# Layer one's sums of exponentials: heads three and four as pairs of 2048 columns on VectorE, heads one and two on Pool

## The chip, the core and the metric

The kernel runs on one core of a Trainium2 chip. The core has a matrix engine (TensorE, PE in the profile), VectorE (DVE), ScalarE (ACT), GpSimd (Pool, POOL) and a queue that issues DMAs (SyncE, SP). The engines run their own instruction streams and wait for one another by semaphores. The metric is the time of one execution in microseconds (us) of device time.

## The reference, cut to what matters

Four layers run one after the other. Layer one (the code calls it `layer0`) takes eight images of 256 channels and 32 x 32 positions. After norms and a small gating network it computes attention twice: eight heads of 32 channels, and two big heads of 128 channels.

```
scores = jnp.einsum('bhqd,bhkd->bhqk', qh, kh) / math.sqrt(hd)
probs = jax.nn.softmax(scores, axis=-1)
standard_out = jnp.einsum('bhqk,bhkd->bhqd', probs, vh)
...
for wqm, wkm, wvm in ((wq0, wk0, wv0), (wq1, wk1, wv1)):
    ...
    sc = jnp.einsum('bqd,bkd->bqk', qm, km) / math.sqrt(qm.shape[-1])
    parts.append(jnp.einsum('bqk,bkd->bqd', jax.nn.softmax(sc, axis=-1), vm))
```

A softmax needs the maximum of each row of scores, the exponentials, and their sum over the 1024 keys. Two feed-forward products, a norm and a residual close the layer. Layers two to four (another attention, a covariance stage and a third attention) are not touched.

## The kernel before, in words

The scores are computed transposed: 128 keys lie on the partitions and 1024 queries along the columns. So a head has NT = 8 key tiles, and one tile of exponentials is 128 x 1024 in fp32. The eight heads are worked on in two groups of four, `heads[0]` and `heads[1]`; `steps` runs over the eight key tiles of group one and then over those of group two. After them come the two big heads.

In a step TensorE computes, for each of the four heads j, a tile of scores (`group_scores`). Between them it computes plain scores of heads that come later, from which only the maxima are wanted: in group one the tiles of group two (four per step), in group two those of the big heads (mostly two per step, behind the heads j = 1 and j = 3). Behind j = 1 and j = 3 it also multiplies half of the last step's exponentials with the values (`group_pv`). Every result goes to one of three PSUM slots in turn (`main`, dealt out by `slot_jobs`), and a slot is filled again only when the job before in it has been drained: a score by ScalarE's exponential, a maximum's scores by VectorE's reduction. TensorE works strictly in order, so one slot that is not free stops it.

ScalarE writes each exponential into `probs` (`pr`), a ring of 8 tiles, two steps deep (`exp`, line 582). An exponential may overwrite its place only when the product with the values and the addition of the tile that lay there are done. VectorE takes the maxima (`maximum`, line 1021).

The sums over the key tiles: for each head, tiles 0 to 6 are added into `sums` (`acc[:, j]`), one 128 x 1024 addition for each tile from 1 on, the first adding tile 0 and tile 1. Tile 7 is added by TensorE in `group_den`, which multiplies both with ones. Who adds is decided by `by_pool`: Pool takes heads one and two for all tiles, and head three up to tile 5 (`POOL_TILES = 6`); VectorE takes head three's tile 6 and head four. That is 17 additions of Pool (`add`, line 497) and 7 of VectorE (`group_add`, line 1035) in a group. VectorE makes its addition for the step before behind its second maximum of a step (the loop index j = 1; the second one, if there are two, at j = 3). The big heads' sums are all Pool's.

The order on each engine is that of its program; nothing is planned by a scheduler. Semaphores `added_pool` and `added_vector` count the additions.

## Time and profile before

| what | value |
|---|---|
| median of 3 runs | 4012.71 us (4006.64 to 4013.43) |
| profiled execution, and its span | 4015.09 us, 4013.4 us |
| TensorE busy | 3450.9 us (86%) |
| VectorE busy | 2596.3 us (65%) |
| Pool busy | 1634.7 us (41%) |
| ScalarE busy | 1416.7 us (35%) |
| additions of Pool in layer one, `sums` and `probs` | 320 in 845.0 us, mean 2641 ns |
| additions of VectorE in layer one, `sums` and `probs` | 96 in 231.0 us, mean 2406 ns |
| granted TensorE clock, mean of the span | 0.939 |

Shares are of the whole span, over four layers with different limits; layer one fills about the first 2500 us. A busy matrix engine is not one at its peak, since the ends of matmuls are modelled. "Idle before, releaser" in a row is how long the engine stood still ahead of the instruction and which line's work ended that. Rows are from the fourth image, which begins at 1053.25 us with its first exponential; the images repeat one another closely.

### The profile page before, as it was taken

The numbers are of one execution on the slowest core, as the hardware profiler recorded it, in microseconds if no ns is written. First come the engines' busy times: TensorE is split into PE (matmuls) and PEld (weight loads), VectorE is DVE, ScalarE is ACT, GpSimd is POOL, SyncE is SP. The second block draws the span as 40 slices with busy tenths as digits, with TensorE's granted clock in tenths as the row PEclk, the third lists the DMA queues.
The fourth block names the chain that finished last, engine by engine and source line by source line (L and its number), as shares of the span: only waits on it lengthen the run. The fifth ranks groups of instructions, "written<-read, shape, count | busy, mean of one in ns | idle before, by whom it ended". The sixth has DMA issues, their size and how long they took to land. (4 is left out here: it accounts for less than half of the span.)

```text
span 4013.4 us, 40186 instructions
## 1 busy us (share of the span) xinstructions
PE 3450.9 (86%) x13616; PEld 2022.4 (50%) x13616; DVE 2596.3 (65%) x2238; ACT 1416.7 (35%) x1487; POOL 1634.7 (41%) x685
## 2 busy tenths in 40 slices
PE   5889889899899889889899896999999699387876
PEld 2444444444444444444444443777777588265654
DVE  2766856766766866866866853677777533466766
ACT  1352442352352352352452442222222121244443
POOL 1553553453453453553553562333333200234335
PEclk8999999999999999999999997999999799598988
DMA  2111111211211211111111111000000200201000
GB/s 82 43 43 47 49 43 43 53 43 43 53 43 43 53 43 43 53 43 45 51 43 48 37 43 43 11 31 31 21 21 32 97 3 1 111 21 39 24 31 32
DMA packets 50076, 168.34 MB, mean 42 GB/s; under 512 B 9056, under 2 KB 10080, under 8 KB 49632
## 3 DMA queue, kind: packets, MB, share of 16 engines
q1 hardware_dynamic: 47712, 157.56, 12.7%
q0 software_dynamic: 2176, 8.39, 0.5%
q8 instruction: 104, 1.70, 0.2%
q14 instruction: 84, 0.69, 0.1%
HBM read 48.21 MB, written 33.55 MB: 20 GB/s over the span
## 5 line engine op out<-in xcount | busy, mean ns | idle before, releaser
L1021 DVE TENSOR_REDUCE l_mcol<-l_slot 128x1 f32<-128x1024 f32 x640 | 765.5, 1219 | 380.1 <-PE l_slot L722 368.9
L497 POOL TENSOR_TENSOR l_sums<-l_sums,l_probs 128x1024 f32<-128x1024 f32 x320 | 845.0, 2641 | 177.2 <-ACT l_probs L582 156.2
L722 PE MATMUL l_slot<-l_stack 96*128 96x512 f32 (+2 forms) x2304 | 776.2, 458 | 110.8 <-DVE l_mcol L1021 45.2
L582 ACT ACTIVATE l_probs<-l_slot 128x1024 f32<-128x1024 f32 x640 | 637.5, 1024 | 615.3 <-PE l_slot L722 302.6
L722 PEld LDWEIGHTS l_slot<-l_stack 96*128 96x128 f32 (+2 forms) x2304 | 412.2, 200 | 562.1 <-ACT l_probs L582 216.3
L817 PE MATMUL l_out<-l_probs,l_v 128*32 128x512 f32 x2048 | 282.2, 627 | 0.0
L858 PE MATMUL l_out<-l_probs,l_v 128*128 128x512 f32 x512 | 249.0, 612 | 28.9 <-ACT l_probs L582 28.9
L497 POOL TENSOR_TENSOR l_sums<-l_probs 128x1024 f32<-128x1024 f32 x64 | 152.4, 2381 | 275.0 <-ACT l_probs L582 264.8
L849 PE MATMUL l_slot<-l_stack 128*128 128x512 f32 x768 | 259.5, 446 | 0.0
L1035 DVE TENSOR_TENSOR l_sums<-l_sums,l_probs 128x1024 f32<-128x1024 f32 x96 | 231.0, 2406 | 2.2 <-POOL l_sums L497 2.2
L504 POOL TENSOR_TENSOR l_qm_km<-l_qm_km,l_combined 128x1024 fp32r<-128x1024 f32 x32 | 75.4, 2355 | 340.2 <-ACT l_combined L629 340.2
L2144 POOL TENSOR_TENSOR l_sum<-l_sum,l_probs 128x1024 f32<-128x1024 f32 x48 | 121.5, 2531 | 211.6 <-ACT l_probs_hi L2203 211.6
L1256 POOL TENSOR_TENSOR l_acc<-l_acc,l_probs 128x1024 f32<-128x1024 f32 x48 | 135.4, 2820 | 149.5 <-ACT l_probs L1318 149.5
L849 PEld LDWEIGHTS l_slot<-l_stack 128*128 128x128 f32 x768 | 143.4, 192 | 94.1 <-issue 67.5
L476 POOL TENSOR_TENSOR l_small<-l_small,l_minus_half 128x2 f32<-128x2 f32 x24 | 16.9, 704 | 405.9 <-DVE l_small L179 405.9
L1501 DVE TENSOR_TENSOR l_probs_lo<-l_probs,l_probs_hi 128x1024 fp32r<-128x1024 f32 x64 | 163.5, 2555 | 2.2
L2371 DVE TENSOR_TENSOR l_probs_lo<-l_probs,l_probs_hi 128x1024 fp32r<-128x1024 f32 x64 | 112.2, 1755 | 74.2 <-ACT l_probs_hi L2203 74.1
L1318 ACT ACTIVATE l_probs<-l_slot 128x1024 f32<-128x1024 f32 x64 | 65.7, 1026 | 266.5 <-PE l_slot L1395 231.7
L858 PEld LDWEIGHTS l_out<-l_probs,l_v 128*128 128x128 f32 x512 | 97.6, 192 | 109.9 <-issue 65.5
L762 PE MATMUL l_slot<-l_w,l_sh 128*128 128x512 f32 x256 | 123.0, 614 | 16.7 <-DVEq L1016 14.2
L1351 PE MATMUL l_out<-l_probs_hi,l_v_hi 128*128 128x512 f32 x256 | 106.4, 416 | 27.1 <-DVE l_probs_lo L1501 27.1
L2246 PE MATMUL l_out<-l_probs_hi,l_v_hi 128*128 128x512 f32 x256 | 112.4, 439 | 18.2 <-DVE l_probs_lo L2371 12.4
(274 smaller groups left out, 6071.5 us busy)
## 6 DMA issues: line engine op xcount, KB each, us to landing
l_stack<-l_probs SPq DMA_DIRECT2D x384, 128.0 KB, 2.6
l_x<-x SPq DMA_DIRECT2D x32, 1024.0 KB, 4.9
l_stack<-l_combined SPq DMA_DIRECT2D x16, 1024.0 KB, 6.5
l_stack<-l_qm_km SPq DMA_DIRECT2D x16, 1024.0 KB, 8.0
l_combined<-x SPq DMA_DIRECT2D x8, 1024.0 KB, 5.9
x<-l_qm_km SPq DMA_DIRECT2D x8, 1024.0 KB, 4.0
x<-l_res SPq DMA_DIRECT2D x8, 1024.0 KB, 4.0
x<-l_x SPq DMA_DIRECT2D x8, 1024.0 KB, 4.1
```

The source lines that it names most:

```text
L497: pool.tensor_tensor(dst, dst if t > 1 else pr[:, tile_at[hd, 0] % RING], pr[:, tile_at[hd, t] % RING], ALU.add)\
L582: act.activation(pr[:, e % RING], slots.tile(f"s_{hd}_{t}")[:], ACT.Exp, scale=scale).then_inc(exped.sem, 1)
L722: mm = pe.matmul(out, l, r[:, h * HALF:(h + 1) * HALF], start=i == 0, stop=i == len(left) - 1)
L762: mm = pe.matmul(slots.tile(job)[:, i * 2 * C:(i + 1) * 2 * C], sh[:, c, t * P:(t + 1) * P], wv[:, c], start=c == 0, stop=c == CK - 1)
L817: mm = pe.matmul(po[j * HD:(j + 1) * HD, h * HALF:(h + 1) * HALF], v[:, t, at:at + HD], pr[:, tile_at[heads[g][j], t] % RING, h * HALF:(h ...
L849: pe.matmul(out, keys[i][:, t * P:(t + 1) * P], queries[l][:, cols], start=k == 0, stop=False)
L858: mm = pe.matmul(out, v[:, t, C + b * P:C + (b + 1) * P], p_, start=t == 0, stop=t == NT - 1)
L1021: dve.tensor_reduce(mcol[:, i, t:t + 1], slots.tile(job)[:], AX.X, ALU.max).then_inc(slots.free_sem(job), 1)
L1035: dve.tensor_tensor(acc[:, j], acc[:, j] if t > 1 else pr[:, tile_at[hd, 0] % RING], pr[:, tile_at[hd, t] % RING], ALU.add)\
L1256: pool.tensor_tensor(acc[:], pr[:, 0] if t == 1 else acc[:], pr[:, t % RING], ALU.add).then_inc(added.sem, 1)
L1501: dve.tensor_tensor(plo[:, t % SPLITS], pr[:, t % RING], phi[:, t % SPLITS].bitcast(F32), ALU.subtract).then_inc(split.sem, 1)
L2144: pool.tensor_tensor(acc[:], pr[:, 0] if t == 1 else acc[:], pr[:, t % RING], ALU.add).then_inc(added.sem, 1)
```

## The change

Pool now adds heads one and two only, 12 additions in a group. VectorE adds heads three and four together: their tiles lie side by side in `probs` and in `sums`, so one instruction covers 2 x 1024 = 2048 columns, 6 of them in a group. The pair for the step before is issued behind the second maximum of a step (j = 1), and in key tile two, where it is the first pair, at j = 0. `pair_added` counts these, `added` counts Pool's, and the exponentials and `group_den` wait for the one that covers their heads.

```
-    POOL_TILES = 6
-
     def by_pool(hd, t):
-        return hd in bigs or any(hd in group[0:2] or (hd == group[2] and t < POOL_TILES) for group in heads)
+        return hd in bigs or any(hd in group[:HG // 2] for group in heads)
...
+    pool_adds = [(hd, t) for hd, t in tiles if t and by_pool(hd, t) and not summed_by_pe(hd, t)]
+    pair_adds = [(g, t) for g, t in steps if 0 < t < NT - 1]
...
+                    elif by_pool(*before):
+                        act.wait_ge(added.sem, added.at(n, added_at[before]))
                     else:
-                        taken = added[added_by[before]]
-                        act.wait_ge(taken.sem, taken.at(n, added_at[before]))
+                        act.wait_ge(pair_added.sem, pair_added.at(n, pair_added_at[int(before[0] in heads[1]), before[1]]))
...
+            def pair_add(n, g, t):
+
+                dve.wait_ge(exped.sem, exped.at(n, tile_at[heads[g][HG - 1], t] + 1))
+                k = pair_added_at[g, t]
                 if k > 1:
-                    dve.wait_ge(added[1].sem, added[1].at(n, k - 1))
-                dve.tensor_tensor(acc[:, j], acc[:, j] if t > 1 else pr[:, tile_at[hd, 0] % RING], pr[:, tile_at[hd, t] % RING], ALU.add)\
-                   .then_inc(added[1].sem, 1)
+                    dve.wait_ge(pair_added.sem, pair_added.at(n, k - 1))
+                two = acc[:, HG // 2:HG]
+                first, new = (tile_at[heads[g][HG // 2], i] % RING for i in (0, t))
+                dve.tensor_tensor(two, two if t > 1 else pr[:, first:first + HG // 2], pr[:, new:new + HG // 2], ALU.add)\
+                   .then_inc(pair_added.sem, 1)
...
-                        if k and j % 2:
-                            prev_g, prev_t = steps[k - 1]
-                            own = [i for i in range(HG) if (heads[prev_g][i], prev_t) in adds[1]]
-                            if j // 2 < len(own):
-                                group_add(n, prev_g, own[j // 2], prev_t)
+                        if t > 1 and j == (0 if t == 2 else 1):
+                            pair_add(n, g, t - 1)
```

VectorE before, at key tile two of group one (L1021 is a maximum read from a PSUM slot, L1035 the addition, the other rows wait or count):

```order
L1021 TENSOR_REDUCE l0_mcol<-l0_slot0 128x1
L97 REGISTER_ALU
L1021 TENSOR_REDUCE l0_mcol<-l0_slot2 128x1
L1028 ISA
L1035 TENSOR_TENSOR l0_sums<-l0_probs 128x1024
L97 REGISTER_ALU
L1021 TENSOR_REDUCE l0_mcol<-l0_slot2 128x1
```

The same place on VectorE in the changed kernel (L1020 is the maximum, L1030 the addition of the pair):

```order
L1020 TENSOR_REDUCE l0_mcol<-l0_slot0 128x1
L1024 ISA
L1030 TENSOR_TENSOR l0_sums<-l0_probs 128x2048
L97 REGISTER_ALU
L1020 TENSOR_REDUCE l0_mcol<-l0_slot2 128x1
L97 REGISTER_ALU
L1020 TENSOR_REDUCE l0_mcol<-l0_slot2 128x1
```

The addition moved ahead of the step's second maximum and covers twice the columns; the second and the third maximum use the same slot 2 in both. In the later key tiles it stays behind the second maximum.

Pool before, at its first additions of a group (L497 is an addition; with one source name it adds tile 0 and tile 1, with two it adds on to the sums):

```order
L497 TENSOR_TENSOR l0_sums<-l0_probs 128x1024
L493 REGISTER_ALU
L496 ISA
L497 TENSOR_TENSOR l0_sums<-l0_probs 128x1024
L493 REGISTER_ALU
L496 REGISTER_ALU
L497 TENSOR_TENSOR l0_sums<-l0_probs 128x1024
L493 REGISTER_ALU
L496 REGISTER_ALU
L497 TENSOR_TENSOR l0_sums<-l0_sums,l0_probs 128x1024
```

And Pool in the changed kernel, at the same place (L496 is the addition now):

```order
L496 TENSOR_TENSOR l0_sums<-l0_probs 128x1024
L492 REGISTER_ALU
L495 ISA
L496 TENSOR_TENSOR l0_sums<-l0_probs 128x1024
L492 REGISTER_ALU
L495 REGISTER_ALU
L496 TENSOR_TENSOR l0_sums<-l0_sums,l0_probs 128x1024
```

Head three's addition is gone from each step, and key tile two's first addition follows key tile one's second directly.

## Rows read from the trace of the kernel before

**Rows 1.** Busy time by stage, groups one and two; window, length, busy (count), clock.
```profile
1053.20:1115.90 62.70, 56.49 (x254) 26.52 (x254) 53.44 (x40) 33.73 (x37) 44.67 (x17) 0.95 0.03 10
1115.90:1173.10 57.20, 53.54 (x275) 22.62 (x276) 35.18 (x24) 34.36 (x37) 45.56 (x17) 0.91 0.16 64
```

**Rows 2.** The two adding lines; duration in ns, least, median and most.
```profile
L1035 DVE TENSOR_TENSOR l_sums<-l_sums,l_probs x96: 1207/2674/3429, 174.7 to 2371.4; 128x1024 f32<-128x1024 f32 x96
...
L497 POOL TENSOR_TENSOR l_sums<-l_sums,l_probs x320: 2339/2389/3410, 165.7 to 2433.5; 128x1024 f32<-128x1024 f32 x160
```

**Rows 3.** Timeline, group one's steps four to six; start, us, engine, line, operation.
```profile
1086.96 3.11 DVE L1035 TENSOR_TENSOR l_sums<-l_sums,l_probs 128x1024 f32<-128x1024 f32 x1
...
1091.26 2.74 PE L722 MATMUL l_slot<-l_stack 97*128 97x512 f32 x8 [0.79 <-DVE l_mcol L1021]
...
1092.19 1.02 ACT L582 ACTIVATE l_probs<-l_slot 128x1024 f32<-128x1024 f32 x1 [2.55 <-PE l_slot L722]
...
1094.82 2.38 POOL L497 TENSOR_TENSOR l_sums<-l_sums,l_probs 128x1024 f32<-128x1024 f32 x1
...
1095.18 3.11 DVE L1035 TENSOR_TENSOR l_sums<-l_sums,l_probs 128x1024 f32<-128x1024 f32 x1
...
1097.28 3.22 POOL L497 TENSOR_TENSOR l_sums<-l_sums,l_probs 128x1024 f32<-128x1024 f32 x1
```

**Rows 4.** Timeline, VectorE's two-column operation, beside Pool's additions and alone.
```profile
904.16 2.23 DVE L182 TENSOR_TENSOR l_small<-l_small,l_vec 128x2 f32<-128x2 f32 x1 [0.97 <-POOL l_small L476]
...
1294.98 0.16 DVE L182 TENSOR_TENSOR l_small<-l_small,l_vec 128x2 f32<-128x2 f32 x1 [0.89 <-POOL l_small L476]
```

**Rows 5.** Timeline, group one from Pool's first addition to key tile two.
```profile
1061.69 1.03 ACT L582 ACTIVATE l_probs<-l_slot 128x1024 f32<-128x1024 f32 x1 [0.55 <-PE l_slot L722]
...
1062.79 2.38 POOL L497 TENSOR_TENSOR l_sums<-l_probs 128x1024 f32<-128x1024 f32 x1 [10.29 <-ACT l_probs L582]
...
1068.85 1.94 ACT L582 ACTIVATE l_probs<-l_slot 128x1024 f32<-128x1024 f32 x2 [1.70 <-PE l_slot L722]
1069.16 1.23 DVE L1021 TENSOR_REDUCE l_mcol<-l_slot 128x1 f32<-128x1024 f32 x1 [0.90 <-PE l_slot L722]
...
1071.69 1.67 PE L722 MATMUL l_slot<-l_stack 97*128 97x512 f32 x6
...
1072.54 2.14 ACT L582 ACTIVATE l_probs<-l_slot 128x1024 f32<-128x1024 f32 x2 [1.47 <-POOL l_sums L497]
...
1075.28 1.44 PE L722 MATMUL l_slot<-l_stack 97*128 97x512 f32 x5
```

**Rows 6.** Timeline of group two, by engine: TensorE, VectorE, Pool.
```profile
1125.58 1.06 PE L817 MATMUL l_out<-l_probs,l_v 128*32 128x512 f32 x8
...
1130.79 1.06 PE L817 MATMUL l_out<-l_probs,l_v 128*32 128x512 f32 x8
...
1138.15 2.30 DVE L1035 TENSOR_TENSOR l_sums<-l_sums,l_probs 128x1024 f32<-128x1024 f32 x1
...
1143.56 2.70 DVE L1035 TENSOR_TENSOR l_sums<-l_sums,l_probs 128x1024 f32<-128x1024 f32 x1
...
1166.31 1.22 DVE L1021 TENSOR_REDUCE l_mcol<-l_slot 128x1 f32<-128x1024 f32 x1 [2.70 <-PE l_slot L722]
...
1126.28 7.30 POOL L497 TENSOR_TENSOR l_sums<-l_probs 128x1024 f32<-128x1024 f32 x3 [17.56 <-ACT l_probs L582]
1133.66 39.49 POOL L497 TENSOR_TENSOR l_sums<-l_sums,l_probs 128x1024 f32<-128x1024 f32 x14
```

**Rows 7.** TensorE's waits ahead of a slower clock, and stages with their clock (0.50).
```profile
1155.38 0.38 PE L796 MATMUL l_slot<-l_cst,l_mcol 128*8 128x128 f32 x1 [1.20 <-ACT l_probs L582]
...
1195.63 3.56 PE L858 MATMUL l_out<-l_probs,l_v 128*128 128x512 f32 x4 [4.13 <-ACT l_probs L582]
...
1154.90:1165.20 10.30, 9.25 (x28) 3.69 (x29) 5.33 (x4) 3.54 (x5) 9.99 (x5) 0.50 0.00 0
...
1195.90:1199.30 3.40, 3.40 (x5) 1.36 (x5) 3.10 (x9) 0.59 (x1) 3.16 (x2) 0.50 0.00 0
```

More of the change, by code:

```diff
@@ L231, in layer0 @@
     ROW_BIG1 = 4
-    POOL_TILES = 6
     def by_pool(hd, t):
-        return hd in bigs or any(hd in group[0:2] or (hd == group[2] and t < POOL_TILES) for group in heads)
+        return hd in bigs or any(hd in group[:HG // 2] for group in heads)
     def summed_by_pe(hd, t):
         return hd not in bigs and t == NT - 1
-    added_by = {tile: 0 if by_pool(*tile) else 1 for tile in tiles}
-    adds = [[tile for tile in tiles if tile[1] and added_by[tile] == e and not summed_by_pe(*tile)] for e in range(2)]
-    added_at = {(hd, t): adds[added_by[hd, t]].index((hd, max(t, 1))) + 1 for hd, t in tiles if not summed_by_pe(hd, t)}
+    pool_adds = [(hd, t) for hd, t in tiles if t and by_pool(hd, t) and not summed_by_pe(hd, t)]
+    pair_adds = [(g, t) for g, t in steps if 0 < t < NT - 1]
+    added_at = {(hd, t): pool_adds.index((hd, max(t, 1))) + 1 for hd, t in tiles if by_pool(hd, t) and not summed_by_pe(hd, t)}
+    pair_added_at = {(g, t): pair_adds.index((g, max(t, 1))) + 1 for g, t in steps if t < NT - 1}
     front = ["stat_pre", "stat_norm", "c1", "c2", "c3", "q0", "k0", "q1", "v0", "v1"]
@@ L374, in layer0 @@
         pv_done = sig("pv_done", (G + BIG) * NT)
-        added = [sig("added_pool", len(adds[0])), sig("added_vector", len(adds[1]))]
+        added = sig("added", len(pool_adds))
+        pair_added = sig("pair_added", len(pair_adds))
         inverted = sig("inverted", G + BIG)
@@ L514, in entry @@
                     for j in range(HG):
-                        if (heads[g][j], t) in adds[0]:
+                        if (heads[g][j], t) in pool_adds:
                             add(n, heads[g][j], t, acc[:, j])
@@ L527, in entry @@
                 if follows:
-                    pool.wait_ge(added[0].sem, added[0].at(n, len(adds[0])))
+                    pool.wait_ge(added.sem, added.at(n, len(pool_adds)))
                     ones_in_stack(n + 1)
@@ L826, in group_den @@
                 slots.wait_free(pe, n, job)
-                for e in range(2):
-                    last = [tile for tile in adds[e] if tile[0] in heads[g]][-1]
-                    pe.wait_ge(added[e].sem, added[e].at(n, added_at[last]))
+                pe.wait_ge(added.sem, added.at(n, added_at[heads[g][HG // 2 - 1], NT - 2]))
+                pe.wait_ge(pair_added.sem, pair_added.at(n, pair_added_at[g, NT - 2]))
                 pe.wait_ge(exped.sem, exped.at(n, tile_at[heads[g][HG - 1], NT - 1] + 1))
@@ L1021, in maximum @@
                 dve.tensor_reduce(mcol[:, i, t:t + 1], slots.tile(job)[:], AX.X, ALU.max).then_inc(slots.free_sem(job), 1)
-            def group_add(n, g, j, t):
-                hd = heads[g][j]
-                if (hd, t) not in adds[1]:
-                    return
-                dve.wait_ge(exped.sem, exped.at(n, tile_at[hd, t] + 1))
-                if t > 1 and (hd, t - 1) in adds[0]:
-                    dve.wait_ge(added[0].sem, added[0].at(n, added_at[hd, t - 1]))
-                k = added_at[hd, t]
-                if k > 1:
-                    dve.wait_ge(added[1].sem, added[1].at(n, k - 1))
-                dve.tensor_tensor(acc[:, j], acc[:, j] if t > 1 else pr[:, tile_at[hd, 0] % RING], pr[:, tile_at[hd, t] % RING], ALU.add)\
-                   .then_inc(added[1].sem, 1)
+            def pair_add(n, g, t):
+                dve.wait_ge(exped.sem, exped.at(n, tile_at[heads[g][HG - 1], t] + 1))
+                k = pair_added_at[g, t]
+                if k > 1:
+                    dve.wait_ge(pair_added.sem, pair_added.at(n, k - 1))
[3 more added lines that the diff above has]
+                   .then_inc(pair_added.sem, 1)
             def normalize(n, d, job):
```

8 lines of the change are left out of this document (4 added, 4 removed).

## The prediction

> **What bounds the kernel now.** I read the profile in four steps. First the busy time by stage of one of the eight images of layer one. An image takes 301 us, and the change touches two stages of it: group one (heads one to four of the first half, 62.7 us) and group two (57.2 us). TensorE is busy for 56.5 of the 62.7 us and 53.5 of the 57.2 us, VectorE for 53.4 and 35.2, Pool for 44.7 and 45.6 [rows 1]. No engine is full, so the bound has to be a loop between them.
>
> Second, the two adding lines. The same VectorE addition of 1024 columns took 1207 ns at best and 3429 ns at worst; Pool's took 2389 ns in the middle and 3410 at worst [rows 2]. One step of group one shows why [rows 3]. VectorE's addition is issued at 1095.18, while a Pool addition runs from 1094.82 to 1097.20. VectorE's ends at 1098.29, 1.09 us behind Pool's end. Pool's next begins at 1097.28 and takes 3.22 instead of 2.38, so it waited 0.84 us for VectorE. The two never add at the same time; whoever waits goes next. Even a two-column operation pays: 0.16 us alone, 2.23 us while Pool adds [rows 4]. The Trainium skill says so too (GPSIMD Engine Reference, Specifications): GpSimd's way into SBUF is shared with VectorE instructions that have two SBUF inputs. The trace agrees (1.2 against 3.4 us).
>
> Third, what the addition holds up. In group one VectorE's addition ends at 1090.07 (1086.96 + 3.11) and the next is issued at 1095.18: 5.11 us for four maxima and the scores between them, then 3.11 us for the addition; 8.22 us a step. TensorE waits for a maximum there (0.79 us before 1091.26). So group one is bound by the loop "VectorE addition, two maxima, scores, two maxima", whose length is 5.11 us plus the addition with its wait [rows 3].
>
> Fourth, group two. TensorE alone needs 5.21 us a step there (1125.58 to 1130.79). VectorE's addition ends at 1140.45 and the next is issued at 1143.56, so its loop is 3.11 us plus the addition. But Pool adds without a pause from 1126.28 to 1173.15 (1133.66 + 39.49), 17 additions between VectorE's, and the last steps wait for it [rows 6].
>
> **The change, part by part.** Per group, Pool goes from 17 additions to 12, and VectorE from 7 of 1024 columns to 6 of 2048; there are 16 groups. Arithmetic and semaphores otherwise stay.
>
> *Price of 2048 columns.* The trace has none. Two operands of 2 columns cost 0.16 us [rows 4] and of 1024 columns 1.207 us [rows 2], so 1.05 us per 1024 columns: 2.26 us alone, and 1.09 + 1.05 = 2.14 us behind Pool's end. Bounds: 2.14 us and, as two instructions, 2.41 us. I take 2.15 us after a wait and 2.26 us alone. By the Trainium skill (VectorE: DVE Perf Modes, the section on the TRN2 errata) a fp32 addition costs (columns + 151) / 0.96 ns, an estimate of 2.29 us here; 96 instructions by 0.03 us would add 3 us at most.
>
> *Steady steps of group one.* Let VectorE's addition end at 0. Head one's exponential starts at 2.12 (1092.19 - 1090.07) and takes 1.02; Pool starts 0.07 us behind an exponential when it is free (1061.69 + 1.03 to 1062.79 [rows 5]) and takes 2.38, so it is done at 5.59. VectorE issues its pair at 5.11, waits 0.48, and ends at 5.59 + 2.15 = 7.74. Before 8.22: 0.48 us gained per step. Three gaps are of this kind (between the additions of key tiles two, three, four and five): -1.4 us. The wait is bounded by 0 and 2.38 us, so the step by 7.37 and 9.64 us.
>
> *Key tile two of group one.* Here the pair moves ahead of the second maximum. Pool, with only two additions in the step before (2.38 us each, 0.07 between), is idle by 1067.7. Head one's exponential ends at 1069.87 (1068.85 + 1.02), so Pool adds from 1069.94 to 1072.32. The first maximum ends at 1070.39 (1069.16 + 1.23), the pair is issued 0.08 us ahead of that, waits for 1072.32, and ends at 1074.47. Only then does the second maximum run, to 1075.6. TensorE fills the third maximum in that same PSUM slot (slot 2 in the order of instructions); it reaches this at 1072.15 (1071.69 and two of six matmuls) and now waits to 1075.65, 3.5 us. (Head three's exponential, which waits for the pair, moves from 1072.54 to 1074.5, inside the same stall.) Behind it stand 2.4 to 2.6 us of matmuls ahead of the next step, which began at 1075.28 and would now begin near 1078.1: +2.8 us [rows 5]. If the pair got in ahead of Pool it would be +0.8; the bounds are 0 and 2.8. I take 2.8, since Pool's start lies 0.37 us ahead of the pair's issue by these rows.
>
> *The clock in group one.* After TensorE had idled 4.13 us, the next 3.4 us were granted 0.50, 1.2 instead of 2.4 GHz [rows 7]. An idle time of 3.5 us is next to that. 3.4 us at half speed leave 1.7 us of work undone: +1.7 us; bounds 0 and, for twice the length, 3.4.
>
> *Group two.* In a step Pool still has two additions, 2 x 2.38 + 0.07 = 4.83 us, and head one's exponential is ready early because the scores run ahead. The pair is issued 3.11 us after the last one's end, waits 1.72 and takes 2.15: 6.98 us a step, the length of the shared port's own work. From Pool's first start, 1126.28: the first pair ends near 1133.3, the second, behind three more Pool additions, at 1142.7, the fifth at 1142.7 + 3 x 6.98 = 1163.6. The first maximum of the last step then ends 4.3 us later (two maxima, a fill, a maximum), at 1167.9; before it ended at 1167.53 (1166.31 + 1.22 [rows 6]). So what is saved in port work is lost in waits of TensorE that are spread over the steps instead of standing at the end: +0.3 us. Bounds: -8 us (no wait, five steps of 3.11 + 2.26 = 5.37 us) and +0.3.
>
> *The clock in group two.* TensorE now idles 6.98 - 5.21 = 1.8 us in each step. Before, the clock fell to 0.50 for 10.3 us at 1154.9, where Pool was the limit anyway [rows 7]. Such a stretch earlier would do 5.15 us of work in 10.3, for which the port needs 6.9: +3.4 us. A short one is nearly hidden by the idle time. I take +1.2, between 0 and 3.4.
>
> *Rest.* The stage of the two big heads starts from TensorE's order and its own exponentials; Pool's and VectorE's earlier end at the end of group two (1165.8 instead of 1173.15) is not waited for there. I cost it at nothing; if its norms do start earlier and count, it is 2 us an image less.
>
> Sum per image: 2.8 - 1.4 + 1.7 + 0.3 + 1.2 = 4.6 us; eight images: 36.8 us. The profiled execution took 4015.09 us (span 4013.4), so 4051.9; the median of the runs is 2.4 us less (4012.71), so I predict 4049 us.
>
> **The rivals.** *Faster: group two follows the port's work.* Port time per group is 17 x 2.44 + 7 x 1.09 = 49.1 us before and 12 x 2.44 + 6 x 2.15 = 42.2 us after, 6.9 us less. For it: Pool has no pause over the whole of group two [rows 6] and the exponentials wait for it at its end. Against it: the pair is issued into the middle of a Pool addition each step. If group two ends 6.9 us earlier and group one loses 1.4, it is 5.5 us an image, 44 us: 3969. It decides where the pair's mean wait in group two is under about 0.9 us. The Trainium skill speaks for this side (GPSIMD Engine Reference, Engine selection): elementwise addition belongs on VectorE, two inputs being about twice as slow on GpSimd. Alone the trace agrees, 1.21 against 2.38 us; beside Pool VectorE's median was 2.67 against Pool's 2.39.
>
> *No clock.* The idle times are too short to lower the granted clock: 1.7 us an image, 14 us, 4026. Against it: the 10.3 us at half clock before, which followed shorter waits.
>
> *Much slower.* Every pair waits a whole Pool addition: 9.64 us a step in group one, 5.7 us an image over my sum, and group two's clock falls for long, 2.2 more: 12.5 us an image, 100 us, 4113. Against it: head one's exponential comes 2.12 us behind the pair's end, which fixes the phase.
>
> *Nothing.* Gains and losses cancel, or the group's end is set by something unseen: 4013.
>
> **How the numbers follow.** Forecast 0.43 (its own range 4030 to 4072); faster 0.24; no clock 0.18; much slower 0.10; nothing 0.05. Within 0.2% (8 us, about what a measurement here can tell from no change) fall "nothing" and a third of "no clock": 0.11. Slower is 0.43 + 0.12 + 0.10 = 0.65, faster 0.24. The range that leaves 2 in 10 out cuts into the faster case and into the much slower one: 3975 to 4095.
>
> **What would show it.** Right: about 2.6 us for the 2048-column addition in steady steps of group one and 3.9 in group two; steps of 7.7 us in group one, but 10 us or more at key tile two with TensorE idle 3.5 us and the clock at 0.50 behind it; steps near 7 us in group two. Wrong: pairs of 2.3 us in group two (rival one); or no idle time of TensorE in key tile two; or an exponential that waits for VectorE's pair in every step.

## The result, and the profile after

The changed kernel took 4039.84 us (median of 4 runs, 4037.25 to 4043.07) against 4009.68 us for the kernel before in the same comparison. The ratio is 1.0074, 95% interval 1.0061 to 1.0088: about 30 us slower. The profiled execution took 4040.93 us; its span is 4039.2 us against 4013.4.

The page's busy times say where to begin. Pool lost 116.5 us of work (1634.7 to 1518.2), VectorE gained 40.2 (2596.3 to 2636.5), TensorE's work stayed (3450.9 to 3449.4), and the span grew:

```profile
span 4039.2 us, 39812 instructions
...
PE 3449.4 (85%) x13616; PEld 2020.3 (50%) x13616; DVE 2636.5 (65%) x2222; ACT 1414.6 (35%) x1487; POOL 1518.2 (38%) x605
```

So no engine got busier by what was lost; something waits longer. The groups of instructions by line (busy us, mean ns of one, then the idle time before them and what ended it) name it; TensorE's score matmuls before, then after:

```profile
L722 PE MATMUL l_slot<-l_stack 96*128 96x512 f32 (+2 forms) x2304 | 776.2, 458 | 110.8 <-DVE l_mcol L1021 45.2 <-ACT l_probs L582 43.4 <-issue 13.0
...
L722 PE MATMUL l_slot<-l_stack 96*128 96x512 f32 (+2 forms) x2304 | 776.6, 459 | 149.6 <-DVE l_mcol L1020 108.0 <-ACT l_probs L582 19.2 <-issue 13.9
```

TensorE's score matmuls now stand still for 149.6 us instead of 110.8, 108.0 of them for a maximum of VectorE (l_mcol) instead of 45.2. This sum does not yet say where the time was lost. By stages over the eight images, the waits for maxima grew from 3.0 to 48.4 us in group two and from 27.2 to 44.6 us in group one. In group two they replaced others: TensorE's waits for ScalarE fell there from 25.4 to 3.2 us, and the waits of ScalarE's exponentials for Pool's additions from 70.8 to 0.3 us. The stages below show that group two kept its length and group one did not. In group two of the fourth image before, ScalarE's waits for Pool read as follows (us in total, times, longest); after, there is no such row in this stage:

```profile
ACT l_probs L582 <- POOL l_sums L497: 8.5, 6, 2.1
```

The two adding lines, which answer to [rows 2] (least, median and most ns of one):

```profile
L1030 DVE TENSOR_TENSOR l_sums<-l_sums,l_probs x80: 2279/2728/3801, 178.8 to 2398.0; 128x2048 f32<-128x2048 f32 x80
L1030 DVE TENSOR_TENSOR l_sums<-l_probs x16: 3806/3944/4262, 165.3 to 2359.8; 128x2048 f32<-128x2048 f32 x16
...
  ACT l_probs L582: 37.0, 16
...
L496 POOL TENSOR_TENSOR l_sums<-l_sums,l_probs x256: 2339/2390/4317, 165.0 to 2465.3; 128x1024 f32<-128x1024 f32 x128
```

The pair alone takes 2279 ns. The 16 first pairs, one in each group, never get that: 3806 at best, 4262 at worst. Those 16 are also the only additions of VectorE that an exponential waited for (37.0 us, 16 times). Pool pays too: one of its additions took 4317 ns, 1.93 us of it waiting.

The stages of the fourth image, in the columns of [rows 1], and below them group two of the second image:

```profile
1062.60:1129.10 66.50, 58.19 (x253) 26.84 (x253) 55.19 (x39) 33.58 (x37) 38.09 (x12) 0.93 0.03 11
1129.10:1186.30 57.20, 52.35 (x275) 22.30 (x277) 40.60 (x25) 34.26 (x36) 38.05 (x12) 0.94 0.16 63
518.70:575.90 57.20, 49.53 (x275) 21.18 (x277) 40.61 (x25) 34.24 (x36) 38.02 (x12) 1.00 0.16 64
```

Group one went from 62.7 to 66.5 us, group two from 57.2 to 57.2. The table takes the same fourth image apart: each number is the time from the start of head one's exponential in one key tile to that in the next, from ScalarE's timeline.

| key tile | 0 | 1 | 2 | 3 | 4 | 5 | 6 | 7 |
|---|---|---|---|---|---|---|---|---|
| group one before | 8.44 | 7.16 | 7.33 | 7.80 | 8.21 | 8.21 | 8.22 | 7.25 |
| group one after | 8.69 | 7.16 | **11.92** | 7.82 | 7.81 | 7.81 | 7.89 | 7.39 |
| group two before | 9.23 | 5.03 | 5.50 | 5.82 | 5.39 | 7.48 | 11.22 | 7.56 |
| group two after | 9.23 | 5.04 | 6.91 | 5.23 | 8.39 | 5.25 | 9.43 | 7.77 |

Added over the eight images, group one took 504.6 us before and 531.4 after. Key tile two alone grew by 39.9 us (58.6 to 98.5); the other seven steps together shrank by 13. Group two grew by 1.2 us (459.2 to 460.4). The last exponential of layer one's attention began 31.8 us later (2464.2 against 2432.4), and group one's 26.8 us are most of that. What follows it took 6 us less than before in these two profiled executions, so that their spans differ by 25.8 us only; the change does not touch layers two to four, and the 6 us stay unexplained.

Key tile two of group one in the timeline, by engine (start, us, engine, line, operation, and in brackets the idle time before and what ended it); it answers to [rows 5]:

```profile
1079.88 4.26 DVE L1030 TENSOR_TENSOR l_sums<-l_probs 128x2048 f32<-128x2048 f32 x1
1084.06 1.21 DVE L1020 TENSOR_REDUCE l_mcol<-l_slot 128x1 f32<-128x1024 f32 x1
...
1079.61 6.74 POOL L496 TENSOR_TENSOR l_sums<-l_sums,l_probs 128x1024 f32<-128x1024 f32 x2 [2.42 <-ACT l_probs L582]
...
1084.17 1.02 ACT L582 ACTIVATE l_probs<-l_slot 128x1024 f32<-128x1024 f32 x1 [3.52 <-DVE l_sums L1030]
...
1085.33 2.29 PE L722 MATMUL l_slot<-l_stack 96*128 96x512 f32 x6 [3.32 <-DVE l_mcol L1020]
```

Pool's addition starts at 1079.61, VectorE's pair is issued 0.27 us later and ends at 1084.14, 2.15 us behind the end of the first of Pool's two additions (1079.61 + 2.38 = 1081.99). Only then comes the second maximum, and TensorE, which refills that slot, stands still for 3.32 us. ScalarE stands still as well, for 3.52 us: head three's exponential waits for the pair itself. Directly behind, TensorE runs at 0.50, the lower of its two levels:

```profile
1086.10:1089.50 3.40, 3.40 (x13) 0.96 (x11) 2.44 (x2) 1.02 (x1) 0.25 (x1) 0.50 0.00 0
```

A later step of group one, which answers to [rows 3]:

```profile
1091.53 6.74 POOL L496 TENSOR_TENSOR l_sums<-l_sums,l_probs 128x1024 f32<-128x1024 f32 x2 [5.18 <-ACT l_probs L582]
...
1093.34 2.71 DVE L1030 TENSOR_TENSOR l_sums<-l_sums,l_probs 128x2048 f32<-128x2048 f32 x1
...
1098.16 2.08 ACT L582 ACTIVATE l_probs<-l_slot 128x1024 f32<-128x1024 f32 x2 [2.34 <-PE l_slot L722]
...
1099.35 6.76 POOL L496 TENSOR_TENSOR l_sums<-l_sums,l_probs 128x1024 f32<-128x1024 f32 x2 [1.07 <-ACT l_probs L582]
...
1101.15 2.72 DVE L1030 TENSOR_TENSOR l_sums<-l_sums,l_probs 128x2048 f32<-128x2048 f32 x1
```

The pair is issued at 1101.15, 0.58 us ahead of the end of Pool's first addition (1099.35 + 2.38 = 1101.73), and ends at 1103.87, 2.14 us behind it. Steps are 7.81 us.

Group two answers to [rows 6]:

```profile
1152.19 3.78 DVE L1030 TENSOR_TENSOR l_sums<-l_sums,l_probs 128x2048 f32<-128x2048 f32 x1
1159.07 3.70 DVE L1030 TENSOR_TENSOR l_sums<-l_sums,l_probs 128x2048 f32<-128x2048 f32 x1
1165.87 3.76 DVE L1030 TENSOR_TENSOR l_sums<-l_sums,l_probs 128x2048 f32<-128x2048 f32 x1
...
1157.16 0.73 PE L722 MATMUL l_slot<-l_stack 128*128 128x512 f32 x2 [1.40 <-DVE l_mcol L1020]
1170.83 0.73 PE L722 MATMUL l_slot<-l_stack 128*128 128x512 f32 x2 [1.43 <-DVE l_mcol L1020]
...
1151.43 27.25 POOL L496 TENSOR_TENSOR l_sums<-l_sums,l_probs 128x1024 f32<-128x1024 f32 x8 [0.26 <-ACT l_probs L582]
```

Each pair waits 1.4 to 1.5 us for Pool (3.7 instead of 2.28), and TensorE then waits 1.4 us for the maximum behind it. Pool's eight additions take 27.25 us, 3.41 each instead of 2.38. Fewer instructions, each held up longer: the stage's length stays at 57.2 us in six of the eight images. In the seventh and the eighth it was 58.5 and 58.6; the seventh, in the columns of [rows 1]:

```profile
2045.90:2104.40 58.50, 51.05 (x275) 21.82 (x277) 41.63 (x27) 34.38 (x37) 38.03 (x12) 0.97 0.16 62
```

In these two TensorE was granted 0.50 for 3.4 us near the end, from 50.5 and 50.7 us into the stage on, and the last step took 9.0 us instead of 7.76. In the fourth image it was 0.50 twice for 3.4 us, from 28.7 and from 42.3 us on: the fifth step took 8.39 us where the second image's took 6.88, and the sixth 5.25 instead of 6.85. There nothing was lost.

### The profile page after: what moved, and what is told of

Its sections match the earlier page's. It is cut to its first block and busy times, and to the rows that moved or that the text cites. A ratio compares the mean times of both kernels' runs of the same rounds, so it can differ in the third digit from the quotient of the medians.

```text
span 4039.2 us, 39812 instructions
## 1 busy us (share of the span) xinstructions
PE 3449.4 (85%) x13616; PEld 2020.3 (50%) x13616; DVE 2636.5 (65%) x2222; ACT 1414.6 (35%) x1487; POOL 1518.2 (38%) x605
## 3 DMA queue, kind: packets, MB, share of 16 engines
q0 software_dynamic: 2176, 8.39, 0.5%
## 5 line engine op out<-in xcount | busy, mean ns | idle before, releaser
L1020 DVE TENSOR_REDUCE l_mcol<-l_slot 128x1 f32<-128x1024 f32 x640 | 764.0, 1219 | 356.3 <-PE l_slot L722 353.0
L722 PE MATMUL l_slot<-l_stack 96*128 96x512 f32 (+2 forms) x2304 | 776.6, 459 | 149.6 <-DVE l_mcol L1020 108.0
L496 POOL TENSOR_TENSOR l_sums<-l_sums,l_probs 128x1024 f32<-128x1024 f32 x256 | 768.6, 3002 | 260.1 <-ACT l_probs L582 249.2
L1030 DVE TENSOR_TENSOR l_sums<-l_sums,l_probs 128x2048 f32<-128x2048 f32 x80 | 242.9, 3036 | 0.0
L496 POOL TENSOR_TENSOR l_sums<-l_probs 128x1024 f32<-128x1024 f32 x48 | 114.2, 2378 | 281.0 <-ACT l_probs L582 261.6
L2363 DVE TENSOR_TENSOR l_probs_lo<-l_probs,l_probs_hi 128x1024 fp32r<-128x1024 f32 x64 | 110.8, 1732 | 74.2 <-ACT l_probs_hi L2195 74.1
```

The source lines that it names most:

```text
L496: pool.tensor_tensor(dst, dst if t > 1 else pr[:, tile_at[hd, 0] % RING], pr[:, tile_at[hd, t] % RING], ALU.add)\
L722: mm = pe.matmul(out, l, r[:, h * HALF:(h + 1) * HALF], start=i == 0, stop=i == len(left) - 1)
L1020: dve.tensor_reduce(mcol[:, i, t:t + 1], slots.tile(job)[:], AX.X, ALU.max).then_inc(slots.free_sem(job), 1)
L1030: dve.tensor_tensor(two, two if t > 1 else pr[:, first:first + HG // 2], pr[:, new:new + HG // 2], ALU.add)\
L2363: dve.tensor_tensor(plo[:, t % SPLITS], pr[:, t % RING], phi[:, t % SPLITS].bitcast(F32), ALU.subtract).then_inc(split.sem, 1)
```

## The experiments

The theory: VectorE's and Pool's additions exclude each other, one whole instruction at a time. The loss is the first pair of group one, which starts just behind Pool's addition and holds up the second maximum and head three's exponential; the later pairs gain a little; group two breaks even. The rival: a pair of 2048 columns costs by its own length ahead of the maxima, in every step and in both groups, and Pool has no part in it.

### The first pair behind the second maximum

```
-                        if t > 1 and j == (0 if t == 2 else 1):
+                        if t > 1 and j == (0 if t == 2 and g else 1):
```

> The changed kernel, but in group one the first pair (key tile two) stands behind the second maximum, as in all later steps; group two is left as it is. Theory A (the loss sits in key tile two of group one, because the pair, issued 0.37 us after Pool's addition has begun, holds back the second maximum and with it the PSUM slot that TensorE needs next): that step falls from 11.9 us to 9.3 us, or to 10.9 us if the clock still falls, since only head three's exponential waits for the pair now; group one 63.9 to 65.4 us; 4020 to 4032 us. Theory B (the loss is the longer addition itself, wherever it stands): the step stays at 11.9 us and the time at 4040 us.

Measured 4039.29 us, ratio 1.0067 (1.0051 to 1.0084): no measurable gain, so the time that was expected missed. The profiled execution, the shortest of four (4033.93 to 4043.86 us), does show a gain in the stage: key tile two took 10.4 to 11.2 us instead of 11.7 to 13.0, and group one 522.0 us over eight images instead of 531.4 (65.3 an image, as theory A expected). So the step followed theory A in part, and the median time theory B. The timeline there, by engine:

```profile
1081.01 2.72 DVE L1030 TENSOR_TENSOR l_sums<-l_probs 128x2048 f32<-128x2048 f32 x1
...
1083.76 1.94 ACT L582 ACTIVATE l_probs<-l_slot 128x1024 f32<-128x1024 f32 x2 [3.52 <-DVE l_sums L1030]
...
1084.84 0.73 PE L722 MATMUL l_slot<-l_stack 96*128 96x512 f32 x2 [2.31 <-ACT l_probs L582]
```

The second maximum is no longer held up and the pair takes 2.72 us, but ScalarE waits 3.52 us for it as before, and now TensorE stands 2.31 us behind ScalarE. The releaser changed from VectorE's maximum to the exponential. So two waits stood side by side at the first pair, and moving it past one leaves the other. The reason is in the ring: the exponentials of key tile two overwrite the tiles of key tile zero, and those are read by one addition only, the first, which adds tiles zero and one.

### The first pair ahead of the first maximum

```
+                        if (g, t, j) == (0, 2, 0):
+                            pair_add(n, g, t - 1)
...
-                        if t > 1 and j == (0 if t == 2 else 1):
+                        if t > 1 and j == (0 if t == 2 else 1) and (g, t) != (0, 2):
```

> The changed kernel, but in group one the first pair stands ahead of key tile two's first maximum, where Pool is idle. Theory A: it takes 2.3 us without a wait, key tile two's step is 8.5 us, group one about 62.8 us, TensorE idles 1.2 us and the clock stays at 1.00 behind it; 4010 us, the same as the kernel before. Theory B: as slow as the changed kernel, 4040 us.

Measured 4019.71 us, ratio 1.0017 (1.0007 to 1.0027). About three quarters of the loss (0.57 of 0.74%) are gone by the place of one instruction in each image. VectorE and Pool at key tile two:

```profile
1070.68 2.28 DVE L1030 TENSOR_TENSOR l_sums<-l_probs 128x2048 f32<-128x2048 f32 x1
...
1072.54 5.09 POOL L496 TENSOR_TENSOR l_sums<-l_sums,l_probs 128x1024 f32<-128x1024 f32 x2 [2.41 <-ACT l_probs L582]
```

The pair is first now and runs at its own 2.28 us; Pool, issued at 1072.54, pays instead (5.09 for two additions, 0.3 of it waiting). Key tile two took 8.42 to 8.50 us in five of the eight images, as expected, and 9.65, 9.54 and 11.03 in the three in which the clock fell to 0.50 behind it, for 3.4, 3.4 and 6.8 us. That gives the price of the clock on an otherwise equal step: about 1.1 us for 3.4 us at the lower level, 2.6 for 6.8. The three images cost 4.8 us together. Group one took 504.4 us over the eight images, as much as before the change. The profiled execution took 4013.35 us, near the low end of ten (4010.68 to 4027.09); the 6.6 us by which the median lies above the kernel before (4013.07 in the same comparison) are therefore open.

### The change in group two alone

```
+    def first_of_vector(g, t):
+        return HG // 2 if g or t == NT - 2 else HG - 1
```

(VectorE adds the heads from this one on; in group one that is head four alone up to key tile five, as before. The last two additions of group one, heads three and four of key tile six, are one instruction here and were two before; so it is in the later runs wherever a group is called "as before".)

> The change in group two alone; in group one Pool and VectorE add as before (head four on VectorE, head three on Pool up to key tile five, the last step's two as one instruction). Theory A: group two 57.2 us as in both kernels, group one 62.6 us; 4010 us, no change. Theory B (longer additions of VectorE cost in either group): half of the loss, 4025 us.

Measured 4019.35 us, ratio 1.0012 (1.0002 to 1.0022). That lies between the two expectations, nearer to theory A. Group one is as before (505.0 us over eight images against 504.6), group two 462.6 against 459.2. The 3.4 us come from three images of 58.8 us, in which the clock was 0.50 for 3.4 us in the third step; the other five took 57.2 to 57.3. So the pairs there gain nothing, and cost little.

### The change in group one alone

The same function with `if not g or t == NT - 2`, and the first pair where the change puts it.

> The change in group one alone, with its first pair where the change puts it (in key tile two, between the two maxima); group two as before the change. If the time of the change is lost in group one at key tile two, nearly all of it is here: group one 65.5 to 66.7 us against 62.6, group two 57.7 as before, and the time is 4031 to 4040 us (ratio 1.005 to 1.007). If it is lost in group two's longer additions (rival), the time is 4013 to 4020.

Measured 4041.6 us, ratio 1.0073 (1.0059 to 1.0087): the whole of the change's loss. Group one took 532.3 us over eight images (531.4 in the change), key tile two 98.5 (98.5), group two 459.2 as before.

### Three heads on VectorE in group two

```
+    def first_of_vector(g, t):
+        return 1 if g else HG // 2 if t == NT - 2 else HG - 1
```

> Group one as before; in group two VectorE adds heads two, three and four in one instruction of 3072 columns, Pool head one alone. Theory A (group two is as long as the work at the port that the two share, and one step's port work falls from 6.98 us to 2.38 + 3.2 = 5.6 us, so that VectorE's loop of 3.11 + 3.3 = 6.4 us is the longer one): group two 54 to 56 us, 3990 to 4003 us. Rival (VectorE's own work is the bound in group two, the port is not): each step is 1 us longer, group two 62 us, 4050 us.

Measured 4028.39 us, ratio 1.0035 (1.0022 to 1.0047): a clear miss, theory A expected it to be faster; the rival's 62 us for group two and 4050 us missed too. VectorE, TensorE and Pool in group two:

```profile
1146.66 4.86 DVE L1036 TENSOR_TENSOR l_sums<-l_sums,l_probs 128x3072 f32<-128x3072 f32 x1
1155.12 3.35 DVE L1036 TENSOR_TENSOR l_sums<-l_sums,l_probs 128x3072 f32<-128x3072 f32 x1
...
1152.71 1.22 PE L725 MATMUL l_slot<-l_stack 128*128 128x512 f32 x2 [2.50 <-DVE l_mcol L1023]
...
1160.45 2.39 POOL L499 TENSOR_TENSOR l_sums<-l_sums,l_probs 128x1024 f32<-128x1024 f32 x1 [6.71 <-ACT l_probs L585]
```

Pool is now idle for up to 6.71 us between its additions, so the additions of the two engines no longer fill the stage. Still group two took 470.0 us over eight images, 10.8 more than before. The addition is 3.35 us alone and 4.86 when it meets Pool, and TensorE waits 2.50 us for the maximum that stands behind it. So what is saved on Pool is lost in VectorE's order, as a block that its own maxima cannot pass.

### Pool's additions cut to two columns

Left out here: the sums of heads one and two, in which Pool adds only the first 2 of 1024 columns (the other columns are set once, at the start).

```
+                wide = slice(0, N if hd in bigs else 2)
+                pool.tensor_tensor(dst[:, wide], dst[:, wide] if t > 1 else pr[:, tile_at[hd, 0] % RING, wide], pr[:, tile_at[hd, t] % RING, wide], ALU.add)\
```

> The changed kernel with Pool's additions of both head groups cut to the first 2 of 1024 columns (the other columns of the sums of heads one and two are left out); Pool's order, its waits and its additions for the last heads stay as they are. If VectorE and Pool keep each other out of the local memory, one whole instruction at a time, the pair of heads three and four is no longer held up behind an addition of Pool: it lasts 2.28 us (its own length alone) everywhere, key tile two falls from 11.92 to about 9 us, the later steps of group one from 7.82 to about 7.4 and group two from 57.2 to about 52; some 8 us per image, about 3975 us (3950 to 3995). If instead what costs is the length of the pair itself in VectorE's order, ahead of the maxima, the steps stay at 7.8 and group two at 57, and the time at 4030 to 4040.

Measured 3937.91 us, ratio 0.9824 (0.9809 to 0.9839). The pairs on VectorE, then key tile two of the fifth image, then one of Pool's two-column additions in group two:

```profile
L1033 DVE TENSOR_TENSOR l_sums<-l_sums,l_probs x80: 2279/2281/2321, 174.4 to 2292.9; 128x2048 f32<-128x2048 f32 x80
...
1331.74 2.28 DVE L1033 TENSOR_TENSOR l_sums<-l_probs 128x2048 f32<-128x2048 f32 x1
...
1335.21 1.67 PE L725 MATMUL l_slot<-l_stack 96*128 96x512 f32 x6 [1.34 <-DVE l_mcol L1023]
...
1397.31 2.18 POOL L499 TENSOR_TENSOR l_sums<-l_sums,l_probs 128x2 f32<-128x2 f32 x1 [0.72 <-ACT l_probs L585]
```

With nothing to wait for, a pair takes 2279 to 2321 ns in all places, the steady steps of group one are 7.38 us and group two is 49.9, 7.3 less. The rival expected 7.8 and 57: it falls. (That the exponentials wait less for Pool's sums can't be the reason: in group two of the changed kernel they waited 0.3 us for them in eight images.) The time lies some 12 us below the range expected, since group two gave 7 us and not 5. Key tile two is 8.4 to 8.5 us in the five images without a fallen clock and 9.7 in the three with 3.4 us at 0.50, a price of 1.3 us. So the pair's own length costs 1.1 us there (8.43 against 7.33 before), and the wait for Pool and the clock behind it the rest of the 4.6 (11.92 against 7.33). The last row is the same rule seen from Pool: two columns, 0.20 us at the median in this kernel, took 2.18 us because a pair had been issued ahead of it.

### The pair as two instructions of 1024 columns

```
-                dve.tensor_tensor(two, two if t > 1 else pr[:, first:first + HG // 2], pr[:, new:new + HG // 2], ALU.add)\
-                   .then_inc(pair_added.sem, 1)
+                for i in range(HG // 2):
+                    last = dve.tensor_tensor(two[:, i], two[:, i] if t > 1 else pr[:, first + i], pr[:, new + i], ALU.add)
+                last.then_inc(pair_added.sem, 1)
```

> The changed kernel with each addition of 2048 columns written as two of 1024 columns one after the other, at the same place in VectorE's order, the second one alone announcing the end. If the two engines take turns by whole instructions, and the one that waits goes next, Pool's addition gets in between the two wherever one is waiting: the second half then starts 2.4 us late, the pair takes about 5 us instead of 2.7 beside Pool, TensorE's wait behind it in group one grows by 2 us or so per step, and the time is well over that of the changed kernel (4080 us or more). If VectorE keeps the memory for instructions that stand back to back, or the turn is not by whole instructions, the two halves take about 2.4 to 2.7 us together and the time is that of the changed kernel, 4040.

Measured 4221.17 us, ratio 1.0521 (1.0505 to 1.0538). VectorE, Pool and TensorE, from key tile two on (x2: two instructions back to back, shown as one row):

```profile
1480.72 6.47 DVE L1031 TENSOR_TENSOR l_sums<-l_probs 128x1024 f32<-128x1024 f32 x2
1497.43 4.96 DVE L1031 TENSOR_TENSOR l_sums<-l_sums,l_probs 128x1024 f32<-128x1024 f32 x2
...
1480.46 5.66 POOL L496 TENSOR_TENSOR l_sums<-l_sums,l_probs 128x1024 f32<-128x1024 f32 x2 [2.42 <-ACT l_probs L582]
...
1488.39 2.93 PE L722 MATMUL l_slot<-l_stack 96*128 96x512 f32 x6 [5.53 <-DVE l_mcol L1020]
```

The first row can be followed by ends. Pool's first addition runs from 1480.46 to 1482.84; VectorE's first half, issued at 1480.72, waits for that and ends about 1.1 us later; Pool's second addition, ready in the meantime, goes next and ends at 1486.12 (1480.46 + 5.66); the second half ends at 1487.19, 1.07 us behind it. Two instructions of 1.21 us took 6.47, and TensorE's wait behind them grew from 3.32 to 5.53 us. So the turn is taken by whole instructions, and Pool gets in even between two that stand back to back. The expectation that VectorE keeps its turn falls. The Trainium skill (SBUF — State Buffer, Who interferes with whom) calls the port pair that VectorE and GpSimd share an exclusive lock, and says that the order of issue decides who is held up. These ends agree, to 0.1 us. The same skill (Perfetto Trace Analysis, Optimizing Scalar/DVE Operations) says that breaking up instructions may let work finish sooner where an engine that is not saturated causes bubbles elsewhere. Here it cost 4.5% more than the whole pair.

### Pairs from key tile two on, and group two as before

```
+    def first_of_vector(g, t):
+        return HG // 2 if t == NT - 2 or not g and t > 1 else HG - 1
...
-                        if t > 1 and j == (0 if t == 2 else 1):
+                        if t > 1 and j == 1:
```

> The change in group one alone and only from key tile two's sums on: at key tile one VectorE adds head four alone and Pool head three, as before the change; from then on VectorE adds heads three and four of group one in one instruction. Group two is as before the change. If the cost of the change is that key tile two's exponentials of heads three and four wait for a first pair that starts too late, and the gain that the later steps are shorter (7.82 against 8.22), then key tile two is back at about 7.4 us, group one takes 61.6 us against 62.6, and the time is 4002 to 4007 us (about 0.2% under the kernel before). If the pairs cost time in every step (rival), group one takes 63 us or more and the time is 4013 or more.

Measured 4005.61 us, ratio 0.9987 (0.9978 to 0.9996): faster than before by 0.13%, a narrow gain. Group one took 491.8 us over eight images against 504.6, 61.5 on average; the steps are the ones expected:

```profile
1367.03 1.65 DVE L1036 TENSOR_TENSOR l_sums<-l_probs 128x1024 f32<-128x1024 f32 x1
...
1374.36 2.72 DVE L1036 TENSOR_TENSOR l_sums<-l_sums,l_probs 128x2048 f32<-128x2048 f32 x1
...
1382.17 2.72 DVE L1036 TENSOR_TENSOR l_sums<-l_sums,l_probs 128x2048 f32<-128x2048 f32 x1
...
1367.73 2.00 ACT L585 ACTIVATE l_probs<-l_slot 128x1024 f32<-128x1024 f32 x2 [1.47 <-PE l_slot L725]
```

At key tile two VectorE adds head four alone in 1.65 us, ScalarE's exponentials of heads three and four start at 1367.73 and wait for TensorE only, and the step is 7.33 us, as before the change. From there on pairs come every 7.81 us. What group one lost in the change, it lost at its first pair.

### The same, with the change's pairs in group two

```
+    def first_of_vector(g, t):
+        return HG // 2 if g or t > 1 else HG - 1
```

> As the kernel with pairs from key tile two on in group one, but with the change's pairs in group two as well, from key tile one. Group one 61.6 us as there. If the pairs in group two give back what they cost there (57.2 us in the changed kernel as before), the time is 4003 to 4010 us; if the longer waits there also lower TensorE's clock often enough to count (the change in group two alone measured 0.12% over before), it is about 4 to 6 us over the other one, 4008 to 4015.

Measured 4008.91 us, ratio 0.9997 (0.9988 to 1.0006): no difference from before that can be told. The pairs in group two take back some of what group one gained: group two took 465.6 us over eight images against 461.0 in the kernel above. As the intervals of the two kernels overlap, this is read from the stages alone.

### Pairs in group two from a later key tile

```
-        return HG // 2 if t == NT - 2 or not g and t > 1 else HG - 1
+        return HG // 2 if t >= (NT - 3 if g else 2) else HG - 1
```

> As the kernel with pairs from key tile two on in group one and group two as before, but head three of group two goes to VectorE from key tile five on and not from six. Pool loses one addition of 2.4 us there, so its 14 additions without a break become 13 and the step of 11.25 us, in which the exponentials wait for Pool, gets shorter; against it stands one more pair of some 3.7 to 4.3 us ahead of the maxima. If what counts in group two is the shared memory of VectorE and Pool, the sum of work there stays and group two remains at 57 to 58 us: the time within 3 us of that kernel, 4003 to 4009. If Pool's queue is what sets group two's end, group two falls by about 2 us and the time to 3987 to 3995.

Measured 3999.89 us, ratio 0.9974 (0.9965 to 0.9983). It lies between the two expectations, and so do the stages: group two 451.1 us over eight images (56.3 in nearly all), and the big heads' stage behind it 604.3, against 461.0 and 598.7 in the kernel without this. Over half of what group two gains is given back in the next stage. One image of each, group two and the big heads, first with pairs from key tile five, then without:

```profile
1409.90:1466.20 56.30, 50.97 (x275) 21.36 (x277) 34.98 (x26) 34.47 (x36) 44.69 (x16) 0.97 0.16 65
1466.20:1544.30 78.10, 73.98 (x258) 40.22 (x251) 51.74 (x42) 25.20 (x25) 35.27 (x17) 0.96 0.00 1
...
1410.00:1467.40 57.40, 53.85 (x275) 22.75 (x277) 34.86 (x23) 34.41 (x37) 45.71 (x17) 0.91 0.16 63
1467.40:1544.30 76.90, 72.77 (x258) 39.40 (x251) 54.23 (x45) 25.20 (x26) 35.29 (x17) 0.98 0.00 1
```

In this image the two stages take 134.4 and 134.3 us together: nothing is won in it. Over the eight images 4.4 us are. Why the next stage is longer, no run was made to show.

With `NT - 4`, that is from key tile four on:

> As the kernel before it in this row, with head three of group two on VectorE from key tile four on instead of five (Pool loses one more addition of 2.4 us, VectorE gets one more of 2048 columns). If group two's end goes with the sum of Pool's additions, it falls by another 0.9 us as in the step before it (56.3 to 55.4) and the time to about 3993 us (3989 to 3997). If the pair beside Pool costs as much in TensorE's order as the addition it takes from Pool (rival), which the change itself shows with pairs in all steps (57.2), group two is 56.3 to 57 us and the time 4000 to 4006.

Measured 3997.57 us, ratio 0.9970 (0.9959 to 0.9982), the shortest time of the kernels here that leave nothing out, though its interval and that of the one above overlap nearly whole, so the two are not told apart. Group two took 454.2 us over eight images, more than from key tile five on (56.2 to 57.6 us an image), where the one theory had it at 55.4; the big heads' stage took 602.8. So neither expectation holds by its mechanism: the time lies next to the one's 3989 to 3997 us, and the stage within the other's 56.3 to 57.

## Why the prediction was right, and which terms missed

The time forecast was 4049 us; it was 4039.84. Of the 9 us between them, 3 are the kernel before, which took 4009.68 us in this comparison and 4012.71 in the forecast. The rise was forecast as 37 us and measured as 30. The chain of causes held in group one. The terms that missed most are group two's, 12 us forecast over the eight images and 1.2 measured, and of these the clock. Key tile two missed by 4 us the other way; that the number came so near is to that extent luck.

- **The price of 2048 columns.** Taken at 2.26 us alone and 2.15 behind Pool's end; measured 2.28 and 2.14 to 2.16. The estimate from the Trainium skill (VectorE: DVE Perf Modes, the section on the TRN2 errata), 2.29, fits the lone addition.
- **Steady steps.** Predicted 7.74 us, measured 7.81. The working was right in form, and one part was short: Pool starts 0.17 us behind the exponential (1098.16 + 1.02 to 1099.35) and not 0.07. With that the sum is 2.11 + 1.02 + 0.17 + 2.38 + 2.14 = 7.82. Three gaps gave 1.1 us in the fourth image and not 1.4. All steps but key tile two were 13 us shorter over the eight images (1.6 each): 10 in these gaps, and 3 in the last step, which the forecast did not have. Before, that step took 8.6 to 8.7 us in three images, in which the clock had fallen to 0.50 for 3.4 us, and 7.25 in the others; after, the clock did not fall there and it took 7.3 to 7.4.
- **Key tile two and the clock behind it.** Predicted +2.8 and +1.7 us. Measured +4.6 us in five images (11.7 to 12.0) and +5.7 in three (13.0), 5.0 on average. The phase was right: the pair was issued 0.27 us behind Pool's start (0.37 predicted) and TensorE stood still 3.32 us (3.5). Of the two sizes, the clock's is smaller by the runs, 1.1 to 1.3 us for 3.4 us at the lower level, but in three images it lasted 6.8 us (2.6 us). By these prices the stall's is 3.1 to 3.5, and not 2.8. I had waved off head three's exponential, which waits for the pair, as hidden in the same stall. So it was; but the run with the pair behind the second maximum shows it as a second wait of nearly the same length, which decides as soon as the first is gone.
- **Group two.** Predicted +0.3 us an image and +1.2 for the clock, measured +0.15 for both together. The pair's 3.9 us were 3.7 to 3.8, the steps between later pairs 6.8 to 6.9 where 6.98 had been forecast. The gain in port work was indeed lost in waits for maxima.
- **The clock in group two: the term that missed.** Predicted +1.2 us an image, 9.6 in all. In three images the clock did not fall, and in three it fell for 6.8 us and cost nothing, as the rows of the second and the fourth show: 57.20 us at a granted clock of 1.00 and 57.20 at 0.94. TensorE was busy for 49.5 us of the one and 52.4 of the other: it worked slower inside the time in which it would have waited, and the step behind the long one was as much shorter. In the two images in which it fell near the end of the stage it cost 1.3 and 1.4 us, 2.7 in all or 0.3 an image. I should have priced it by its cover, step by step, as I had done for the drop of 10.3 us before the change [rows 7].

By terms the measured sum is 5.0 - 1.6 + 0.1 = 3.5 us an image, 28 us where 37 (4.6 an image) had been forecast. The medians differ by 30; the terms are from one profiled execution of each kernel, and their spans differ by 25.8.

The rivals. *Faster, group two follows the port's work*: its premise was half true. Without Pool's columns group two does fall, by 7.3 us, but that run takes away nearly all of Pool's work there and not the 6.9 us that the rival counted on. As long as Pool adds, a pair in each step is issued into its additions, and moving two heads or three to VectorE in all steps did not shorten the stage. Moving head three in the last key tiles only did, by 1.2 us an image from key tile five on, over half of it given back in the next stage. The rule named there from the Trainium skill (GPSIMD Engine Reference, Engine selection), that elementwise additions belong on VectorE, held here in part only: with three heads of group two on VectorE the time was 4028.39 us against 4013.07 before, and with pairs in the later key tiles alone 3997.57 against 4010.05. *No clock*: the clock fell behind key tile two in every image. *Much slower*, with a whole Pool addition waited for in each step: the steady wait in group one was 0.4 to 0.6 us; that case needs a pair issued just behind Pool's start, which in group one only the first pair was. *Nothing*: excluded by the interval.

One sign that I named as proof against the forecast was an exponential that waits for a pair in every step. It waited in one step of each group, the first pair's, 16 times in all.

What stays open: the stages outside group one took about 5 us more over the eight images than before, 1.2 of them group two, and the rest no run was made to explain; and how far exactly the loss at key tile two divides into stall and clock, as no profiled image of the changed kernel had that step without a fallen clock.

## What to carry to other kernels

Where two engines exclude each other by whole instructions, place an instruction by what the other engine starts just ahead of it: the same addition cost 2.28 us or 4.26 us by its place, and most of the 30 us hung on the first pair of group one in each image, not on the pairs that repeat. Where waits for one engine only take the place of waits for another, as in group two, their sum says nothing of the time. Look for what only the first of a series holds: here the first addition is the only reader of the first two ring tiles of its heads, so the exponentials that follow into those places hung on it, and giving the first step the smaller addition made the whole faster than before. A slower clock is to be priced by the idle time that covers it, step by step: in group two 6.8 us at 0.50 cost nothing in three images, and 3.4 us at other places of the stage cost 1.3 to 1.6.

## What the runs showed of the hardware that was not expected

- An addition that waits for the other engine gets in between two additions that stand back to back: two of 1.21 us took 4.5 to 6.5 us in all where Pool got in.
- A small instruction waits as long: an addition of Pool over two columns took 0.20 us by itself and 2.18 behind a pair of VectorE.
- 3072 columns in one addition took 3.35 us alone; by the formula of the Trainium skill quoted in the prediction it would be an estimate of 3.36.
- An addition of VectorE that has waited ends sooner behind Pool's end than its own length: 1.08 us for 1024 columns (1.21 alone), 2.15 for 2048 (2.28) and 3.22 for 3072 (3.35). The difference is 0.13 us for all three, so it does not grow with the columns. That part of a fixed cost runs while it waits would fit this; no run was made to show it.
